# Cross-attention on one core: key tiles mixed two per visit of TensorE, seven visits a step

## What was changed

- A step's order on TensorE is a string: `L` a logits product, `S` half a row of scores, `M` a whole tile mixed, `T` the transposition of the maxima, `P` the denominators. The 13 `M` stand in seven places, six of them pairs; `P` stands just before one of the pairs.
- TensorE no longer sums the weights of the four tiles `REST` (`total` is gone). GpSimd instead issues DMAs that accumulate: tiles 5, 8 and 11 are added into the buffer of tile 2, each DMA after the one before it has landed, and a fourth DMA adds that buffer into `sum_pool`. The eight adds of GpSimd a step stay.
- VectorE's maxima are a plain reduction of the scores; the mask enters by extra matmuls, only where it is not zero, and `mask_max` is loaded only then.
- The logits take three PSUM banks in turn (two before), shared with `T` and `P`; `denom` has no bank of its own.
- One slice of the output weights, not three, is loaded ahead of the output stage.

```diff
-EARLY = 3
+EARLY = 1
...
-    LAG = 2
-    POOL = (0, 1, 3, 4, 6, 7, 8, 9, 10)
-    REST = tuple(st for st in range(ST) if st not in POOL)
+    REST = (2, 5, 8, 11)
+    POOL = tuple(st for st in range(ST) if st not in REST)
     RINGS = (4, 2)
-    DENSE = [st == SUMS_AT or (st - LAG) % ST in REST for st in range(ST)]
-    PACE = [(1, 1, 0, 1) if DENSE[st] else (1, 0, 0, 1) if st == TURN_AT else (1, int(st == 9), 1, 0) for st in range(ST)]
+    BASES = 2
+    ORDER = "LLLSLSLLSLMSLLSLMMSLLSLLSLSLLSLMMSLLSLLSLSLLSLMMSLLSLLSLSLLSLPMMLSLSLLLSLSTMMLLSLLSLSLLSLSLLSLMMSLS"
+    FIRST_MIX = 1
+    BANKS = 3
...
+            def add_rest(quad, s, k):
+                step, st = quad * QUAD + s, REST[k]
+                pool.wait_ge(exp_done, quad * (QUAD * ST * G) + (s * ST + st + 1) * G)
+                if k == 1:
+                    pool.wait_ge(mix_done, quad * (QUAD * ST) + (s * ST + REST[0] + 1 + MIX0))
+                else:
+                    pool.wait_ge(rest_added, step * (16 * (len(REST) - 1)) + 16 * (k - 1))
+                pool.sem_inc(pool_seen, 1)
+                pool.dma_start(weights[buffer(s, REST[0])][:], weights[buffer(s, st)][:], accum_op=ALU.add).then_inc(rest_added, 16)
+
+            def merge(step, s):
+                pool.wait_ge(pool_added, step * NPOOL + NPOOL)
+                pool.wait_ge(rest_added, step * (16 * (len(REST) - 1)) + 16 * (len(REST) - 1))
+                pool.sem_inc(pool_seen, 1)
+                pool.dma_start(sum_pool[s % 2][:], weights[buffer(s % QUAD, REST[0])][:], accum_op=ALU.add).then_inc(rest_merged, 16)
+
+            def sums(quad, s, first=False):
+                for n in range(NPOOL):
+                    for k, st in enumerate(REST):
+                        if k and POOL[n] < st < POOL[n + 1]:
+                            add_rest(quad, s, k)
+                    add(quad, s, n)
+                    if n == 0 and not first:
+                        merge(quad * QUAD + (s - 1), s - 1)
...
-            def total(quad, tile):
...
-                sum_heads(denom, ones[0:w, :], weights[buffer(s, st)], w, st == REST[0], False)
...
             def denominators(step, s):
-                pe.wait_ge(pool_added, step * NPOOL + NPOOL)
-                sum_heads(denom, ones[:], sum_pool[par], P, False, True).then_inc(denom_done, 1)
+                pe.wait_ge(rest_merged, step * 16 + 16)
+                sum_heads(logit[SUMS % BANKS], ones[:], sum_pool[s % 2], P, True, True).then_inc(denom_done, 1)
...
             def maxima(quad, m, j):
-                nc.vector.tensor_tensor_reduce(
-                    masked_row[j][:].rearrange("p (c s) -> p c s", c=2), score[j][:, :, 0:w],
-                    mask_max[:, lt, s0:s0 + 2 * w].rearrange("p (c s) -> p c s", c=2), 1.0,
-                    half if j else -FMAX, ALU.add, ALU.max, whole if j else half).then_inc(max_done, 1)
+                nc.vector.tensor_reduce(half_max[m // NROW % 2][:, k % G, k // G, j:j + 1], score[j][:, :, 0:HALVES[j][2]], mybir.AxisListType.XY, ALU.max).then_inc(max_done, 1)
...
             def exponents(quad, s, u):
+                    if st == REST[0]:
+                        act.wait_ge(rest_merged, quad * (16 * QUAD) + (16 * before + 16))
+                    else:
+                        act.wait_ge(mix_done, quad * (QUAD * ST) + (before * ST + old + 1 + MIX0))
+                        if old in POOL:
+                            act.wait_ge(pool_added, quad * (QUAD * NPOOL) + (before * NPOOL + max(POOL.index(old), 1)))
+                        else:
+                            act.wait_ge(rest_added, quad * (QUAD * 16 * (len(REST) - 1)) + 16 * (before * (len(REST) - 1) + REST.index(old)))
```

More of the change, by code:

```diff
@@ L443, in attend, with exists, bank_before @@
     NB = L // LQ
+    def exists(step, u):
+        k = USES[u]
+        return -1 <= step < NSTEP - 1 if k == "T" else step >= (k == "P")
+    def bank_before(step, u):
+        while True:
+            u -= BANKS
+            if u < 0:
+                step, u = step - 1, u + len(USES)
+            if step < -1:
+                return None
+            if exists(step, u):
+                return step, u
     def ring(st):
-        return (POOL, RINGS[0], 0) if st in POOL else (REST, RINGS[1], RINGS[0])
+        return (POOL, RINGS[0], BASES) if st in POOL else (REST[1:], RINGS[1], BASES + RINGS[0])
     def buffer(s, st):
+        if st == REST[0]:
+            return s % BASES
         tiles, size, first = ring(st)
@@ L454, in tile_before @@
     def tile_before(s, st):
+        if st == REST[0]:
+            return s - BASES, st
         tiles, size, _ = ring(st)
@@ L546, in load_step, with load_mask_max @@
                 sp.dma_start(v_sb[j][0:SLAST, ST - 1, :], v_dram[bass.ds(b * S + (ST - 1) * P, SLAST), cols]).then_inc(v_in[j], 16)
[L548 to L556, removed]
+            def load_mask_max(a):
+                with sp.If(any_mask > 0):
+                    for lt in range(NLT):
+                        sp.wait_ge(max_done, a * (2 * NROW * KVH) + 2 * G * (lt + 1))
+                        sp.sem_inc(sync_seen, 1)
+                        sp.dma_start(mask_max[:, lt, :], mask_flat[bass.ds(a * LQ + lt * P, P), :]).then_inc(mask_in[lt], 16)
             def load_mask_exp(a):
@@ L577, in store, with store_sums @@
                 sp.dma_start(a_dram[bass.ds(step, 1)].rearrange("a p l -> (a p) l"), mixed_sb[par][:]).then_inc(mixed_stored[par], 16)
+            def store_sums(step, par):
                 sp.wait_ge(denom_copied, step + 1)
@@ L599, in batch @@
                         if n == KVH - 2 and not final:
[L600 to L604, removed]
+                            load_mask_max(a + 1)
+                        if not (first and lq == 0 and n == 0):
+                            store_sums(step - 1, (n - 1) % 2)
                         if not (final and n == KVH - 1):
                             shift(step + 1, (n + 1) % QB)
-                        if n == KVH - 2 and not final:
-                            for lt in range(2, NLT):
-                                mask_landed(a + 1, lt)
             load_step(0, 0, 0)
-            for lt in range(NLT):
-                load_mask(0, lt)
+            load_mask_max(0)
             load_step(0, 0, 1)
-            for lt in range(NLT):
-                mask_landed(0, lt)
             load_step(0, 0, 2)
@@ L654, in _, with clamp_max @@
             pool.wait_ge(flag_done, 1)
             any_mask = pool.value_load(flag[0:1, 0:1], min_val=0, max_val=1)
-            with pool.Fori(0, NLQ) as a:
-                with pool.If(any_mask > 0):
[L658 to L666, removed]
+            def clamp_max(a, lts):
+                for lt in lts:
+                    pool.wait_ge(mask_in[lt], a * 16 + 16)
+                    pool.sem_inc(mask_max_seen, 1)
+                    nc.gpsimd.tensor_scalar(mask_max[:, lt, :], mask_max[:, lt, :], -FAR, None, ALU.max).then_inc(mask_ready[lt], KVH // QUAD)
@@ new lines, in clamp_exp, with queries @@
+            def clamp_exp(a):
+                pool.wait_ge(mask_exp_in, a * (16 * NLT) + 16 * NLT)
+                pool.sem_inc(mask_exp_seen, 1)
+                nc.gpsimd.tensor_scalar(mask_exp[:], mask_exp[:], -FAR, None, ALU.max).then_inc(mask_exp_ready, KVH // QUAD)
+            def queries(a, first=False, final=False):
+                with pool.If(any_mask > 0):
+                    clamp_exp(a)
+                for n in range(KVH):
+                    if n >= KVH - 2 and not final:
+                        with pool.If(any_mask > 0):
+                            clamp_max(a + 1, range(0, 2) if n == KVH - 2 else range(2, NLT))
+                    sums(a * (KVH // QUAD) + n // QUAD, n % QUAD, first and n == 0)
@@ L668, in _ @@
+            with pool.If(any_mask > 0):
+                clamp_max(0, range(NLT))
+            queries(0, first=True)
+            with pool.Fori(1, NLQ - 1) as a:
+                queries(a)
+            queries(NLQ - 1, final=True)
+            merge(NSTEP - 1, QUAD - 1)
         @block.tensor
@@ L684, in scores @@
                     pe.wait_ge(max_done, quad * (2 * QUAD * NROW) + (2 * m + j - 1 + MAX0))
+                if masked and h == 0 and j == 0:
+                    pe.wait_ge(mask_ready[lt], quad + (m // (QUAD * NROW) + 1))
                 s0, s1, w = HALVES[j]
                 for c, start in enumerate((s0, s1)):
-                    last = nc.tensor.matmul(score[j][:, c, 0:w], q_sb[buf][0:STACK, h, lt * P:(lt + 1) * P], k_sb[buf][0:STACK, start:start + w], start=True, stop=True)
+                    last = nc.tensor.matmul(score[j][:, c, 0:w], q_sb[buf][0:STACK, h, lt * P:(lt + 1) * P], k_sb[buf][0:STACK, start:start + w], start=True, stop=not masked, skip_group_check=masked)
+                    if masked:
+                        last = nc.tensor.matmul(score[j][:, c, 0:w], ident[:], mask_max[:, lt, start:start + w], start=False, stop=True, skip_group_check=True)
@@ L688, in scores, with bank_free @@
```

(99 more changed lines are left out.)

121 lines of the change are left out of this document (40 added, 81 removed).

## What the kernel has to compute

```python
# B=4, L=1024 queries, S=1601 keys, H=1024, 32 heads of 32, 8 key heads (4 query heads share one)
q = hidden_state @ Wq + bq ; k = encoder_hidden_state @ Wk + bk ; v = encoder_hidden_state @ Wv + bv
scores = einsum('bkgld,bksd->bkgls', q, k) / sqrt(32) + mask      # the mask of this case is all zero
attn = softmax(scores, axis=-1)
out = einsum('bkgls,bksd->bkgld', attn, v)                        # back to (b, l, H)
x = out @ Wo + bo + hidden_state
return layernorm(x) * gamma + beta
```

## Baseline

| what | value |
|---|---|
| time, median of 3 runs | 4426.97 us (4420.94 to 4431.41) |
| the profiled execution | 4420.6 us, span 4418.9 us, granted clock 0.977 |
| busy share of the span | PE 96%, PEld 55%, DVE 61%, ACT 51%, POOL 61% |
| window 2500 to 2582 us (attention) | PE busy 81.08 us, DVE 54.74, ACT 53.47, POOL 66.86, granted clock 1.00 |
| exponent of one head and tile, 128x512 (ACT, L871) | mean 598 ns, 52 a step |
| one reduction over 1601 columns in the projection stage (DVE, L347) | mean 1813 ns |
| the maxima of a half row (DVE, L825) | mean 991 and 1055 ns; idle before the first of the two ended 21.0 us by SyncE, which releases the mask |
| `rows<-in_x`, a load of 1024 KB from DRAM | 5.4 us from issue to landing (median) |

### Profiler output for the unedited kernel

One profiled execution on the slowest core, in us unless ns is written; L12 is line 12 of the kernel. 1 busy time (PEld: TensorE's weight loads), 2 busy tenths in 40 slices (PEclk: granted clock), 3 DMA queues, 4 the chain that ended last, 5 costly groups with the idle time before them and its releaser, 6 DMA issues. The chain is left out here.

```text
span 4418.9 us, 82107 instructions
## 1 busy us (share of the span) xinstructions
PE 4240.3 (96%) x26418; PEld 2450.9 (55%) x26418; DVE 2693.0 (61%) x4874; ACT 2249.2 (51%) x3854; POOL 2687.2 (61%) x857
## 2 busy tenths in 40 slices
PE   8999997899999999999999999999999999996998
PEld 7998886444444444444444444444444444443887
DVE  3344443666666666666666666666666666653765
ACT  2222111266666666666666666666666666663111
POOL 1111112377777777777777677776777677775555
PEclk9999999699999999999999999999999999997999
DMA  5345554321212121121112212112211221104664
GB/s 172 135 161 186 200 201 145 90 51 38 65 36 49 40 65 36 36 78 40 36 36 68 48 39 58 43 41 48 65 36 36 49 70 36 35 6 138 190 193 140
DMA packets 253832, 357.34 MB, mean 81 GB/s; under 512 B 123232, under 2 KB 160480, under 8 KB 253408
## 3 DMA queue, kind: packets, MB, share of 16 engines
q1 hardware_dynamic: 227920, 272.37, 22.5%
q0 software_dynamic: 21504, 70.80, 4.2%
q10 hardware_dynamic: 3984, 8.91, 0.5%
HBM read 262.35 MB, written 88.60 MB: 79 GB/s over the span
## 5 line engine op out<-in xcount | busy, mean ns | idle before, releaser
L871 ACT ACTIVATE weights<-logit 128x512 f32<-128x512 f32 (+1 forms) x3328 | 1973.2, 598 | 1155.9 <-PE logit L714 1138.9
L652 POOL TENSOR_TENSOR sum_pool<-sum_pool,weights 128x2048 f32<-128x2048 f32 x448 | 2057.2, 4592 | 303.6 <-ACT weights L871 287.3
L714 PE MATMUL logit<-q_sb,k_sb 98*128 98x512 f32 (+1 forms) x3328 | 1446.0, 439 | 37.1 <-issue 34.1
L825 DVE CUSTOM_DVE_ANT_0 masked_row<-score,mask_max,half_max 128x804 f32<-128x804 f32 x1024 | 1080.2, 1055 | 580.0 <-PE score L687 514.6
L825 DVE CUSTOM_DVE_ANT_0 masked_row<-score,mask_max 128x800 f32<-128x800 f32 x1024 | 1014.4, 991 | 419.6 <-PE score L687 306.2
L687 PE MATMUL score<-k_sb,q_sb 96*128 96x400 f32 (+1 forms) x4096 | 1157.4, 365 | 29.0 <-DMA k_sb<-k_parts 11.1
L714 PEld LDWEIGHTS logit<-q_sb,k_sb 98*128 98x128 f32 (+1 forms) x3328 | 614.8, 185 | 761.6 <-ACT weights L871 638.9
L724 PE MATMUL mixed<-weights,v_sb 128*32 128x256 f32 (+1 forms) x10752 | 1000.6, 444 | 0.0
L687 PEld LDWEIGHTS score<-k_sb,q_sb 96*128 96x128 f32 x4096 | 753.6, 194 | 395.1 <-issue 155.5
L652 POOL TENSOR_TENSOR sum_pool<-weights 128x2048 f32<-128x2048 f32 x64 | 294.3, 4598 | 599.7 <-ACT weights L871 599.7
L724 PEld LDWEIGHTS mixed<-weights,v_sb 128*32 128x32 f32 x10752 | 212.1, 108 | 413.2 <-issue 395.4
(11 more groups left out here) (84 smaller groups left out, 2830.5 us busy)
## 6 DMA issues: line engine op xcount, KB each, us to landing
q_sb<-q_parts SPq DMA_DIRECT2D x192, 256.0 KB, 4.0
k_sb<-k_parts SPq DMA_DIRECT2D x192, 200.1 KB, 5.3
rows<-in_ctx SPq DMA_DIRECT2D x26, 1024.0 KB, 5.2
landing<-in_mask_Bx1xSxS_ff SPq DMA_DIRECT2D x32, 800.5 KB, 5.1
mask_max<-in_mask_Bx1xSxS_ff SPq DMA_DIRECT2D x32, 800.5 KB, 6.4
rows<-in_x SPq DMA_DIRECT2D x16, 1024.0 KB, 5.4
q_parts<-o_hi POOLq DMA_DIRECT2D x64, 256.0 KB, 2.3
q_parts<-o_lo POOLq DMA_DIRECT2D x64, 256.0 KB, 3.1
```

What stands on the lines that cost most here:

```text
L652: nc.gpsimd.tensor_tensor(sum_pool[s % 2][:], first[:], weights[buffer(s, st)][:], ALU.add).then_inc(pool_added, 1)
L714: last = nc.tensor.matmul(bank[0:w, :], k_sb[s][:, keys], q_sb[s][:, h, :], start=True, stop=not masked, skip_group_check=masked)
L825: nc.vector.tensor_tensor_reduce(masked_row[j][:].rearrange("p (c s) -> p c s", c=2), score[j][:, :, 0:w], mask_max[:, lt, s0:s0 + 2 * w]. ...
L871: nc.scalar.activation(weights[buffer(s, st)][0:w, h, :], logit[h % 2][0:w, :], ACT.Exp).then_inc(exp_done, 1)
```

## Measured

Faster: a run takes 10.2% less time than it did.

The kernel after takes 3969.13 us (median; 3963.05 to 3979.18), beside 4423.95 us (4408.57 to 4431.41) for the kernel before on the same chip: ratio 0.8978, 95% interval 0.8947 to 0.9009, 10.2% faster. The forecast was 3980 us, in a range of 3900 to 4120.

What follows compares the result with a forecast made beforehand. TensorE bounds attention before; after, GpSimd leads a nearly even TensorE by a little at 42 us a step. 4427 - 442 (steps) - 21 (mask) + 15 (end) = 3979, say 3980 us, between 3900 and 4120.

Steps and rivals of the forecast that it cites:

- The four sums: TensorE's attention step: the four sums of the rest tiles go, 4 x 0.99 = 4.0 us a step less.
- Fewer visits: TensorE's attention step: the other fifteen visits removed save 15 x 0.25 = 3.8 us, leaving TensorE about 41 us.
- GpSimd as the next bound: Attention step: GpSimd's adds, DMA issues and waits take 41.4 us, ahead of TensorE by a little; 42 us a step taken.
- A plain reduction: VectorE's maxima in the attention: 1.13 ns a column, about 29 us a step.
- The sum: Whole kernel: 64 x (48.9 - 42) = 442 us less in the steps; 4427 - 442 - 21 + 15 = 3979 us.
- the mask's release: Start of the kernel: the wait for the mask's release goes, 21 us less.
- The end: After the steps: the last chain of DMAs and two more late weight slices cost perhaps 15 us.
- The strongest way to the other side: GpSimd's accumulating DMAs: at 14 us each, a step takes about 54 us, the kernel 4750 us; chance of slower 0.08.

## Review

### Why the forecast was right, and where its reason was not

The main cause: TensorE sets the step of the attention before and after, in the kernel after with VectorE close behind it. Away from the ends of the loop's passes a step went from 48.9 to 41.15 us. Of these 7.75 us, the four sums taken from TensorE gave 3.95, and the rest of the change 3.8, most of it by fewer visits (a visit is one stretch of narrow mixing products between the wide ones).

- The four sums. The forecast put 4.0 us a step on them (four visits of 0.99 us). Left out of the kernel before, with nothing else changed but one wait, they were worth 3.95 us a step, and the kernel took 4165.58 us in place of 4428.55. Right.
- Fewer visits. The forecast put 3.8 us a step on fifteen visits fewer, at 0.25 us each. Splitting the seven visits of the kernel after into 24 gave 44.4 us a step and 4196.07 us, so these 17 visits are worth 3.25 us. The kernel before had 22 visits beside its sums; at the measured price of the last ones, 0.12 us, the fifteen are worth some 3.0 us (an estimate). The other 0.8 us of the 3.8 are left for the rest of the rebuilding; plain maxima alone gave 0.05, and the third logit bank and the new order were not tried by themselves. That the forecast's 3.8 us came out so well is partly luck.
- The price of a visit is not one price: from 7 to 13 visits each cost 0.32 us, from 13 to 24 only 0.12. Between these last two the waits of TensorE's weight loads for score banks that VectorE has not read fell from 567 to 104 us in 2500. With the seven visits they were 354. With maxima over half of the columns seven visits took 39.4 us a step. If VectorE hardly held the step up at 24 visits, a visit costs TensorE (44.4 - 39.4) / 17 = 0.29 us throughout, and VectorE adds 1.7 us at 7 visits and 1.9 at 13. This is an estimate; no run made VectorE faster at 13 or 24 visits.
- GpSimd as the next bound. The forecast had it ahead "by a little", at 41.4 us a step. Its own pace with a backlog is 40.0 to 40.5 us, and the step stays at 41.15 us without its accumulating DMAs and also with half of its adds. So this step of the reasoning was wrong: TensorE remained the bound, and the number held because the two engines need nearly the same. GpSimd is close behind: with the loops written out TensorE waited 17.0 us for its merges in 13 places.
- VectorE. A plain reduction was put at 0.90 us a half row, 29 us a step, and VectorE was taken to be off the path. A reduction takes 0.986 us, and VectorE holds 1.7 us of the step: with maxima over half of the columns (and no accumulating DMAs, which by themselves left the step as it was) it was 39.4 us. Half rows of scores placed later before the visits brought nothing (3970.13 us). How much of the other 39.4 us is ScalarE's was not tried.
- The ends of the loop's passes were not in the forecast. A pass is four steps, and the 13 jumps back cost 57 us in all before and 87 after. At a jump TensorE stopped for 1.6 to 4.6 us, for nothing that the profile shows, and then mostly ran for a time at a lower granted clock. The ends without a jump cost nothing, and written out without loops the kernel took 3915.29 us. By the Trainium skill ("Runtime: NRT & Kernel Launch", section "Instruction fetch mechanics") a taken branch whose target is not in the engine's current instruction window has to wait until the target is fetched, which is one reason why kernels prefer full unrolling where possible. The trace agrees, with 3.9 us of stop at one such end and no stops of TensorE's matmuls of this kind without the loops; that the stop is a fetch is not itself seen. An end costs more after than before because the lower clock lasts longer behind it (granted clock 0.70 in the mean of the 14 us behind a stop, against 0.86 before), while the stops are 37.2 us in all against 34.1; where the clock stays at 1.00 an end costs 2.1 to 2.6 us in either kernel. Why the clock stays low longer is open.
- The sum. The forecast's 64 x 6.9 = 442 us of the steps became 454 us for 63 intervals of 7.2 us. In part that is luck: it took an undisturbed step of 48.9 us for the mean before, which was 49.7, and its 42 us, meant as GpSimd's pace, fell near a mean of 42.5 that is TensorE's 41.15 and the jumps. The two omissions nearly cancel.
- The start and the end. The 21 us for the mask's release came as 19.5, but not by the mask alone: plain maxima with the mask still loaded and waited for brought GpSimd's first add forward by 6.4 us. The end, put at 15 us, cost 24.3. Of these, 12.3 lie behind the last step's adds and DMAs (TensorE stands 17.5 us for the last merge, where it stood 2.7 us for the last add before), and 12.0 in the output stage, some 9 of them by the two further late weight slices.
- The strongest way to the other side, an accumulating DMA of 14 us, did not come: it lands after 7.5 us, beside two adds of 4.7, and GpSimd waited 62.7 us in the whole run for the three to land before the merge.

### What to carry to other kernels

Price the removal of work and the removal of switches between kinds of work by themselves, from the engine's own rows; here the removed sums gave 3.95 us of 7.75 a step and the rest came mostly from fewer switches. When two engines come out within 3% of each other, say that the bound is open, and test it by relieving one: a busy share of 94% on GpSimd did not mean that it set the pace. Look at steps one by one: an extra at every fourth step, but not at the fourth steps without a jump back, pointed to the loop and not to the work, and writing the loops out was worth another 1.4%.

### What was not expected of the hardware

- A jump back at the end of a pass stopped TensorE for 1.6 to 4.6 us, and in the 14 us behind the stop the granted clock was 0.51 to 0.63 at eight of the 13 jumps, 0.88 at three and 1.00 at two; the step there took 2 to 7.6 us longer.
- An accumulating DMA of 1 MB between tiles of SBUF landed after 7.5 us, with GpSimd's adds running beside it, against 5.3 us for a plain load of 1 MB from DRAM, and cost GpSimd 0.87 us to issue, against 0.54 for a plain store of 256 KB.
- The adds of GpSimd took 4.74 us in the kernel after, 4.59 before, and an add over 65 partitions took 4.89 us, no less than one over 128.
